# Window attention in two layers: scores computed head by head, tables seeded into the score banks by TensorE, and the order of a step rearranged

### Which function is being tuned?

```python
def layer(x, qkv_w, qkv_b, proj_w, proj_b, scale, table):      # table: mask (A) or bias by head (B)
    xw = windows(group_norm(x, G=32))                          # A: rolled by 3 first
    q, k, v = heads(xw @ qkv_w + qkv_b)                        # 4 heads of 32
    attn = softmax(einsum('whqd,whkd->whqk', q, k) * scale + table)
    out = einsum('whqk,whkd->wqhd', attn, v).reshape(-1, 49, 128) @ proj_w + proj_b
    return x + unwindow(out)
x = layer(x, ..A.., scale=128**-0.5, table=mask)               # 0 or -1e9
x = layer(x, ..B.., scale=32**-0.5, table=rel_bias)
```

### Which lines change?

The scores are computed for one head at a time: 32 rows of channels, 49 columns, 32 matmuls in a step rather than 16 of 64 rows and 98 columns. They come in two passes, the even heads before the attention of `prev` and the odd heads behind it, where TensorE waits for its own even pass. The keys are copied once, into `k_t`, and not twice into `k_pair`. VectorE no longer adds the tables. TensorE writes them into the score banks first, and the scores accumulate onto them: the mask, as a rounded part and a remainder, by four matmuls with an identity (98 columns each, 392 in the last strip of an image), and the bias by two matmuls of 392 columns, whose table holds the rounded part and the remainder in the two halves of its rows. The splits are made once, at the start. The values go to the bank of the keys, so that they wait for the copy of the keys, and the next key projection waits for the copy of the values. The transposes of a step move from the end of TensorE's step to behind the next projections, and for that `probs` exists twice. The order on VectorE, ScalarE and GpSimd changes with it.

```diff
-        v_bank, y_bank = score_banks[:, HP_ORDER[1], :], pt_banks[:, HP_ORDER[0], :]
-        stat_cols = k_bank[:, TOK:TOK + 2]
+        v_bank, y_bank = k_bank, pt_banks[:, HP_ORDER[0], :]
+        stat_cols = q_bank[:, TOK:TOK + 2]
         stat_col = {s: stat_cols[:, i:i + 1] for i, s in enumerate("AB")}
...
-        mask_tab = sb("mask_tab", [128, 2 * PAIRS * N])
+        mask_tab = sb("mask_tab", [128, 2, PAIRS * 2 * N])
+        mask_hi = sb("mask_hi", [128, 2, PAIRS * 2 * N], F32R)
+        mask_lo = sb("mask_lo", [128, 2, PAIRS * 2 * N], F32R)
...
+        bias_round = sb("bias_round", [128, HEADS * N], F32R)
+        bias_parts = sb("bias_parts", [128, HEADS * N], F32R)
+        ident_r = sb("ident_r", [128, 128], F32R)
+        both_halves = sb("both_halves", [128, 128], F32R)
...
-        k_pair = sb("k_pair", [128, WINS, 2, N])
+        k_t = sb("k_t", [128, TOK])
...
+            def split_mask():
+
+                pool.wait_ge(consts_in, 16 * CONSTS)
+                done = in_turn(nc.gpsimd.tensor_copy(mask_hi[:, :, :], mask_tab[:, :, :]))
+                pool.wait_ge(pool_step, done)
+                nc.gpsimd.tensor_tensor(mask_lo[:, :, :], mask_tab[:, :, :], mask_hi[:, :, :].bitcast(F32),
+                                        ALU.subtract).then_inc(mask_split, 1)
...
             def step(u, before, prev, cur, nxt, after):
                 if after is not None and after.strip % STRIPS == 0:
                     publish(after.stream, after.strip // STRIPS)
+                if u == -2:
+                    split_mask()
+                if before is not None:
+
+                    pool.wait_ge(o_hi_done, before.n + 1)
+                    nc.gpsimd.tensor_tensor(o_lo[:, :], o_t[:, :], o_hi[:, :].bitcast(F32), ALU.subtract)\
+                        .then_inc(o_lo_done, 1)
+                if after is not None:
+                    low_part(after)
                 if cur is not None:
                     normalise_probs(cur, 0)
                     normalise_probs(cur, 1)
-                if after is not None:
-                    low_part(after)
-                if prev is not None:
-
-                    pool.wait_ge(o_hi_done, prev.n + 1)
-                    nc.gpsimd.tensor_tensor(o_lo[:, :], o_t[:, :], o_hi[:, :].bitcast(F32), ALU.subtract)\
-                        .then_inc(o_lo_done, 1)
                 at_phase(cur, (SPREAD, PAD), statistics)
...

                 at_least(act, shifted, st.n * 2 + k + 1)
                 hp = HP_ORDER[k]
-                dst = probs[:, 2 * hp:2 * hp + 2].rearrange("p h j k -> p j h k")[:, :, :, 0:N]
+                at_least(act, pt_done, (st.n - 2) * 2 + k + 1)
+                dst = probs[st.n % 2][:, 2 * hp:2 * hp + 2].rearrange("p h j k -> p j h k")[:, :, :, 0:N]
                 nc.scalar.activation(dst, logits[:, hp], ACT.Exp).then_inc(exp_done, 1)

...
-            def copy_keys(st, odd):
+            def copy_keys(st):

                 at_least(act, k_done, st.n + 1)
-                nc.scalar.activation(
-                    k_pair[:, :, odd, :], k_bank[:, 0:TOK].rearrange("p (w k) -> p w k", k=N), ACT.Identity,
-                    bias=b_k_pair[st.stream][:, odd:odd + 1], scale=one_head[:, odd:odd + 1]).then_inc(k_copied, 1)
...
             def step(u, before, prev, cur, nxt, after):
+                if nxt is not None:
+                    copy_keys(nxt)
+                if before is not None:
+                    round_outputs(before)
+                if nxt is not None:
+                    copy_queries(nxt)
                 if prev is not None:
                     copy_probs(prev, 0)
                     copy_probs(prev, 1)
-                for half in range(2):
-                    if cur is not None:
-                        exponentials(cur, half)
-                    if nxt is not None:
-                        copy_keys(nxt, half)
+                if cur is not None:
+                    exponentials(cur, 0)
+                    exponentials(cur, 1)
+                if after is not None:
+                    high_part(after)
                 if nxt is not None:
-                    at_least(act, q_done, nxt.n + 1)
-                    nc.scalar.activation(q_t[:, :], q_bank[:, 0:TOK], ACT.Identity, bias=b_q_scaled[nxt.stream][:, :],
-                                         scale=SCALE[nxt.stream]).then_inc(q_copied, 1)
-                if after is not None:
-                    at_least(act, norm_done, after.n + 1)
-                    nc.scalar.copy(xn_hi[:, :].rearrange("p (w q) -> p w q", q=N), windows_of(xn[after.parity]))\
-                        .then_inc(hi_done, 1)
-                if nxt is not None:
-
-                    at_least(act, v_done, nxt.n + 1)
-                    nc.scalar.copy(v_sb[nxt.n % 3][:, :, :].rearrange("p b c -> p (b c)"), v_bank).then_inc(v_copied, 1)
+                    copy_values(nxt)
                 if prev is not None:
-                    at_least(act, o_done, prev.n + 1)
-                    at_least(act, o_lo_done, prev.n)
-                    for a in range(2):
-                        src = o_banks[:, a, 0:PAIRS * N].rearrange("p (w i j) -> p w i j", i=WS, j=WS)
-                        dst = o_t[:, :].rearrange("p (i w a j) -> p w a i j", w=PAIRS, a=2, j=WS)[:, :, a]
-                        nc.scalar.activation(dst, src, ACT.Identity, bias=b_qkv[prev.stream][:, 2:3])\
-                            .then_inc(o_copied, 1)
+                    take_outputs(prev)
                 at_phase(cur, (MEAN, VAR), stat_copy(act), order="BA")
-                if prev is not None:
-                    at_least(act, o_copied, 2 * prev.n + 2)
-                    at_least(act, y_done, prev.n)
-                    nc.scalar.copy(o_hi[:, :], o_t[:, :]).then_inc(o_hi_done, 1)
...
+            nc.vector.tensor_copy(ident_r[:, :], ident[:, :])
+            for to in (slice(0, WPAD), slice(WPAD, 2 * WPAD)):
+                for of in (slice(0, WPAD), slice(WPAD, 2 * WPAD)):
+                    nc.vector.tensor_copy(both_halves[of, to], ident[of, of])
...

-            def add_table(st, k):
-
+            def row_max(st, k):

                 hp = HP_ORDER[k]
-                at_least(dve, scores_done, st.n * 2 + k + 1)
-                scores = score_logits(hp)
-                if st.stream == "A":
-                    last = int(st.strip % STRIPS == STRIPS - 1)
-                    first = 0 if last else PAIRS - 1
-                    table = mask_tab[:, (last * PAIRS + first) * N:(last + 1) * PAIRS * N]
-                    table = bass.AP(table.tensor, table.offset, [table.ap[0], [N, PAIRS - first], [0, 2], [1, N]])
-                    nc.vector.tensor_tensor(scores[:, first:], scores[:, first:], table, ALU.add).then_inc(biased, 1)
-                else:
-                    if k == 0:
-                        at_least(dve, bias_in, (N + 1) * 16)
-                    table = bias_tab[:, 2 * hp * N:(2 * hp + 2) * N]
-                    table = bass.AP(table.tensor, table.offset, [table.ap[0], [0, PAIRS], [N, 2], [1, N]])
-                    nc.vector.tensor_tensor(scores, scores, table, ALU.add).then_inc(biased, 1)
-
-            def row_max(st, k):
-
-                hp = HP_ORDER[k]
-                at_least(dve, biased, st.n * 2 + k + 1)
+                at_least(dve, scores_done, st.n + 1)
                 nc.vector.tensor_reduce(neg_max[:, hp], score_logits(hp), AX.X, ALU.max, negate=True)\
                     .then_inc(max_done, 1)
...
+            def split_bias():
+
+                dve.wait_ge(bias_in, (N + 1) * 16)
+                nc.vector.tensor_copy(bias_parts[0:WPAD, :], bias_tab[0:WPAD, :]).then_inc(bias_split, 1)
+                nc.vector.tensor_copy(bias_round[WPAD:, :], bias_tab[WPAD:, :]).then_inc(bias_split, 1)
+                dve.wait_ge(bias_split, 2)
+                nc.vector.tensor_tensor(bias_parts[WPAD:, :], bias_tab[WPAD:, :], bias_round[WPAD:, :].bitcast(F32),
+                                        ALU.subtract).then_inc(bias_split, 1)
+
             def step(u, before, prev, cur, nxt, after):
             def step(u, before, prev, cur, nxt, after):
+                if u == BIAS_STEPS + 1:
+                    split_bias()
                 if cur is not None:
-                    sum_probs(cur, 0)
+                    row_max(cur, 0)
+                    row_max(cur, 1)
+                    subtract_max(cur, 0)
+                    subtract_max(cur, 1)
                 if after is not None:
                     normalise(after)
-                if cur is not None:
-                    invert_sums(cur, 0)
-                    sum_probs(cur, 1)
-                    invert_sums(cur, 1)
                 earlier = step_at(u - 3)
                 if earlier is not None and earlier.stream == "A":
                     x1_stats(earlier)
...
                 if cur is not None and cur.stream == "A" and cur.strip + STAT_LEAD < TOTAL:
```

(166 more changed lines are left out.)

### What did one profiled run look like?

One profiled execution on the slowest core, in us unless ns is written; L12 is line 12 of the kernel. 1 busy time (PEld: TensorE's weight loads), 2 busy tenths in 40 slices (PEclk: granted clock), 3 DMA queues, 4 the chain that ended last, 5 costly groups with the idle time before them and its releaser, 6 DMA issues.

```text
span 807.5 us, 37043 instructions; the slowest of 8 cores (804.5 to 807.5 us)
## 1 busy us (share of the span) xinstructions
PE 782.3 (97%) x15568; PEld 701.7 (87%) x15568; DVE 715.4 (89%) x1738; ACT 715.1 (89%) x1570; POOL 489.1 (61%) x642
## 2 busy tenths in 40 slices
PE   4799999999999999999999999999999999999996
PEld 4699899889898998888889898988989899899884
DVE  4789999989999989999999999998988988988884
ACT  0489999999999999999999999999999999999995
POOL 1256576566665666666666666656666566566563
PEclk9699999999999999999999999999999999999997
DMA  8300120011011011111011111000000000001011
GB/s 213 97 3 4 40 57 24 24 44 44 29 44 44 23 44 38 34 44 44 28 43 44 33 35 48 24 13 23 23 13 23 23 13 23 24 29 36 34 42 42
DMA packets 22317, 30.42 MB, mean 38 GB/s; under 512 B 4823, under 2 KB 21128, under 8 KB 22152
## 3 DMA queue, kind: packets, MB, share of 16 engines
q1 hardware_dynamic: 21032, 27.65, 11.3%
q10 hardware_dynamic: 1120, 0.40, 0.2%
HBM read 15.16 MB, written 12.85 MB: 35 GB/s over the span
## 4 chain that ended last, share of the span: by engine, by line
PE 89%; DVE 4%; ACT 3%; DMA 2%; issue 2%; ACTq 0%; POOL 0%; SPq 0%; POOLq 0%; DVEq 0%
PE low_banks L768 24%; PE low_banks L792 16%; PE low_banks L781 14%; PE o_banks L807 11%; PE k_bank L758 3%; PE q_bank L758 3%; PE low_banks L820 3%; PE q_bank L761 3%; PE k_bank L761 3%; PE low_banks L821 3%; PE k_bank L759 3%; PE q_bank L759 3%; PE low_banks L822 3%; DMA ident<-in_ident 1%; ACT probs L498 1%
## 5 line engine op out<-in xcount | busy, mean ns | idle before, releaser
L454 POOL TENSOR_TENSOR probs<-probs,inv_sums 128x392 f32<-128x392 f32 x256 | 212.2, 851 | 231.6 <-DVE inv_sums L701 231.4
L768 PE MATMUL low_banks<-k_pair,q_t 64*49 64x98 f32 x4096 | 213.0, 251 | 1.3 <-ACT q_t L534 1.0
L768 PEld LDWEIGHTS low_banks<-k_pair,q_t 64*49 64x49 f32 x4096 | 182.3, 120 | 20.5 <-issue 2.7
L476 POOL TENSOR_TENSOR o_lo<-o_t,o_hi 128x392 fp32r<-128x392 f32 x128 | 131.8, 1030 | 55.0 <-ACT o_hi L556 55.0
L507 ACT COPY probs_t<-low_banks 128x392 f32<-128x392 f32 x256 | 112.2, 487 | 46.1 <-PE low_banks L781 46.1
L662 DVE TENSOR_TENSOR logits<-low_banks,neg_max 128x392 f32<-128x392 f32 x256 | 143.5, 561 | 4.4
L653 DVE TENSOR_REDUCE neg_max<-low_banks 128x8 f32<-128x392 f32 x256 | 143.4, 560 | 4.4
L498 ACT ACTIVATE probs<-logits 128x392 f32<-128x392 f32 x256 | 138.1, 539 | 5.4 <-DVE logits L662 3.9
L694 DVE TENSOR_REDUCE sums<-probs 128x8 f32<-128x392 f32 x256 | 138.8, 542 | 3.7 <-ACT probs L498 0.8
L781 PE MATMUL low_banks<-ident,probs 113*128 113x113 f32 x1024 | 127.9, 268 | 1.5 <-DVE y_t L678 1.5
L443 POOL TENSOR_TENSOR xn_lo<-xn,xn_hi 128x392 fp32r<-128x392 f32 x128 | 120.7, 943 | 11.0 <-ACT xn_hi L538 11.0
(11 more groups left out here) (108 smaller groups left out, 1303.4 us busy)
## 6 DMA issues: line engine op xcount, KB each, us to landing
out<-y_t SPq DMA_DIRECT2D x64, 196.0 KB, 1.9
xr<-in_x SPq DMA_DIRECT2D x56, 206.5 KB, 2.7
xr<-in_x SPq DMA_DIRECT2D x8, 295.0 KB, 3.2
bias_tab<-in_bias_rev SPq DMA_DIRECT2D x49, 0.8 KB
mask_tab<-in_mask SPq DMA_DIRECT2D x1, 196.0 KB, 5.8
w_qkv_B<-in_qkv_w_B SPq DMA_DIRECT2D x1, 192.0 KB, 6.9
w_qkv_A<-in_qkv_w_A ACTq DMA_DIRECT2D x1, 192.0 KB, 6.1
group_avg<-in_group ACTq DMA_DIRECT2D x1, 64.0 KB, 3.3
```

The costliest lines, as they stand in the source:

```text
L454: nc.gpsimd.tensor_tensor(heads, heads, inv, ALU.mult).then_inc(probs_done, 1)
L476: nc.gpsimd.tensor_tensor(o_lo[:, :], o_t[:, :], o_hi[:, :].bitcast(F32), ALU.subtract)\
L768: last = nc.tensor.matmul(score_banks[half * WPAD:half * WPAD + N, hp, j * 2 * N:(j + 1) * 2 * N], q_t[channels, win * N:(win + 1) * N], k ...
```

### What were the times without the change?

| | |
|---|---|
| time, median of 3 runs | 808.73 us (807.85 to 809.3) |
| profiled execution | 809.31 us, span of its slowest core 807.5 us |
| spans of the 8 cores | 804.5 to 807.5 us |
| granted TensorE clock, mean | 0.984 to 0.99 |
| TensorE matmuls busy | 782.3 us (97%) |
| TensorE weight loads busy | 701.7 us (87%) |
| VectorE busy | 715.4 us (89%) |
| ScalarE busy | 715.1 us (89%) |
| GpSimd busy | 489.1 us (61%) |
| share of TensorE in the chain that ended last | 89% |
| HBM traffic | 35 GB/s over the span |

### What happened to the run time?

New time over old: 1.102, so slower.

| | before | after |
|---|---|---|
| time, median of 10 runs each | 809.26 us (807.85 to 811.13) | 892.18 us (888.79 to 895.0) |
| ratio | | 1.102, 95% interval 1.099 to 1.104 |
| profiled execution, span of its slowest core | 807.5 us | 890.1 us |
| granted TensorE clock, mean by core | 0.984 to 0.99 | 0.947 to 0.961 |
| first key projection starts at | 24.69 us | 28.33 us |

The change made the kernel 83 us slower. The steps carry 127 x (6.62 - 6.01) = 78 us of it and the start 3.6 us. From the page of the kernel after: busy us and share by engine, the granted clock in 40 slices, and the DMA queue that carries instructions (packets, MB, share of 16 engines).

What follows compares the result with a forecast made beforehand. The prediction took TensorE's 5.97 us step as the bound and expected about 5.6 us: -0.35 x 128 = -45 us, with 2 us given back at the start, for 765 us, range 735 to 805.

Steps and rivals of the forecast that it cites:

- TensorE sets the pace, and it has no real gap: TensorE's step: takes 5.97 us, falling without a real gap into its parts; 128 steps are 764 us, start and drain 45.
- The sum: Whole kernel: TensorE's step falls to about 5.6 us, -0.35 x 128 = -45 us, with 2 us given back: 765 us.
- Head-wise scores take about 1.0 us for 1.61: Scores in TensorE's step: 64 instructions of 49 columns take 0.74 to 1.6 us, taken as 1.0, a gain of 0.6.
- Seeds cost 0.3 us: Table matmuls in TensorE's step: bias adds 0.38 us and the mask mostly 4 x 0.05 = 0.2, mean 0.3.
- VectorE and ScalarE shrink and stay off the path: Other engines: VectorE loses 72.9 us of bias adds and the mask's, ScalarE a key copy, 85 us; both off the path.
- The ring of exponential, high part, low part, normalise, transposes and copy: Chain of dependent work across engines: about 5.4 us by its durations, just under the predicted step of 5.6 us.
- The way to the other side, 838 us: Rival: scores stay at 1.6 us, seeds add 0.3, later transposes stall on GpSimd; step 6.2 us; chance of slower 0.11.
- Start: 2 us given back for splitting the mask: Kernel start: splitting the mask into its two parts costs 2 us, once.

### Why was the prediction wrong?

**The main cause of the outcome.** 765 us were forecast for 809, and 892 us were measured. The changed kernel puts 256 short TensorE instructions in a row (64 of even scores, 128 of attention, 64 of odd scores) that pass in 1.65 us; before, the fastest 256 took 5.96 us, but for the drain at the end. TensorE's instructions come in blocks of 16,384 bytes, 256 instructions. Where such a burst uses up a block, TensorE stops until the next is there: 36 to 43 times on each core, 39 to 46 us. The granted clock is at its lower level, 0.5 or 1.2 GHz, for 44 to 72 us on each core between the first steps and the drain, where it was at its upper one throughout before. Steps that ran at it for close to half of their time, with no stop, took 7.32 us and not 5.99, so each us there cost about 0.39, an estimate of 17 to 28 us per core. On the slowest core that is 41 us of stops, about 28 of clock and 5 of waits for GpSimd's remainder of the attention outputs, 74 of the 78 us by which its 127 steps grew. 31 waits that hold nothing, added once to shift the blocks' ends against the steps, moved the time from 868.3 to 923.8 us (one execution each) and the stops from 13 to 26 us per core to 49 to 66. With attention in bfloat16, which takes 64 instructions and not 128 and changes nothing else in the order or the waits, the stops are gone but for one or two per core at most, and the kernel takes 770.5 us, of which shorter attention gives 61 us.

The Trainium skill, "Runtime: NRT & Kernel Launch", section "Instruction fetch mechanics", says that instructions are refilled in 16 KiB blocks of 256 by the engine's own DMA queue while the current block runs. The trace agrees, with 159 transfers of 16,384 bytes. The page also calls the cost of passing a block's end mostly hidden. In the kernel before that is so, at 5.96 us and more for 256 instructions; in the changed one it is not, at 39 to 46 us per core, and the measurement decides.

Point by point:

- **TensorE sets the pace, and it has no real gap.** Right for the kernel before. It was taken over to the kernel after unasked, and this is the step that failed. The sum has no term for a stop or for the lower clock; they and the waits make about 78 of the 127 us between forecast and measurement. It priced the new matmuls by their spacing, 11.6 ns an instruction in attention, and did not ask whether TensorE's instructions can be supplied at that rate for 256 in a row. The trace of the kernel before has no such stretch of fast instructions and no such stop, but it did show both the count of instructions and the transfers that carry them.
- **Head-wise scores take about 1.0 us for 1.61.** Nearly right: 0.55 + 0.54 us, 17 ns an instruction, between attention's 11.6 and the 25 that would have gained nothing. The 1.0 was a choice between these two, so some luck is in it.
- **Seeds cost 0.3 us.** Too low: 0.45 us for the bias and 0.47 for the mask in the trace. The mask's four 98-column matmuls were taken at 0.05 each, by their columns, and start 0.11 apart, more than half of the 0.18 of 392 columns. With the seeds left out the undisturbed step fell from 5.97 to 5.61 us, so their net cost is 0.36 us, and the time by 43 us.
- **The sum, 5.6 us a step.** Wrong even without stops, by 0.37 us a step or 47 of the 127 us. It took 0.05 us off for a wait at the transposes, and these take 0.77 us where they took 0.76. The projections take 0.04 and the values 0.05 us more than before, the output projection 0.03 less. Scores gained 0.52, seeds took 0.45, and the undisturbed step stayed at 5.97 us.
- **VectorE and ScalarE shrink and stay off the path.** Right in kind, and nothing was gained from it. ScalarE's busy time fell by 96 us, near the 85 forecast. VectorE's fell by 27 us only, where 72.9 us of bias adds and 38.7 of mask adds went: its normalisation takes 1121 ns beside a GpSimd instruction and 478 ns without one, and the new order puts them side by side, which costs 69 us of busy time. The order matters for the path too: with all engines' order put back to that before, and the new scores and seeds kept, the step was 6.47 us by a ring through VectorE and the time 890.9 us.
- **The ring of exponential, high part, low part, normalise, transposes and copy takes 5.4 us, just under.** Not contradicted: steps of 5.61 us ran without the seeds, and of 5.53 us with attention in bfloat16.
- **The way to the other side, 838 us, if the scores overlap no better and the later transposes stall.** Its direction is what happened, its mechanism and its size are not: scores did overlap better, and the later transposes did not stall.
- **Start: 2 us given back for splitting the mask.** The first key projection came later by 3.6 us on the slowest core; which part of it the splitting has was not looked into.

What stays open: what brings the half clock. It was not tried without the stops. In the changed kernel 117 of its 127 stretches begin right behind a stop, and it shrinks from 44 to 72 us to 3 to 7 with attention in bfloat16, where the stops are gone. But with the old order it is still 7 to 24 us, where TensorE pauses for VectorE and has next to no stops at the blocks' ends, so other pauses seem to bring it too. And with two satisfied waits ahead of each of attention's matmuls it was about 1120 of 1920 us, with no stop over 0.4 us at all. The Trainium skill, "TensorE: Matmul & The Clock Gate", section "HAM oscillation — how this bites in real kernels", describes a TensorE that waits for data after each burst of matmuls, longer than it pauses here, and starts every next burst at the lower level. The traces here agree that the clock falls after pauses, and show it after pauses of 0.4 to 1.6 us.

### What carries over to other kernels?

Count an engine's instructions, not only their time: find the fastest 256 in a row of TensorE (weight loads, matmuls and waits; a float32 matmul is two of each of the first two), and keep it well over the 2.2 to 2.9 us that pass in the changed kernel from the start of an instruction transfer to the first instruction of its block. In these runs 1.65 us brought 16 to 60 stops per core, by where the blocks' ends fell, and 3.8 us and more brought none to speak of; nothing between was tried. Small matmuls that overlap well are best kept apart by long ones, and a new idle time put down to "issue" at places that wander through the code is read against the instruction's number. A table that TensorE adds for VectorE pays only if TensorE has the time: here it was the engine with none.

### What did the runs show that was not expected?

- The place of the blocks' ends alone is worth 55 us of 870: 868.3 against 923.8 us for the same work in the same order.
- A matmul of 98 columns starts 0.11 us after the one ahead of it, one of 392 columns 0.18 us; a quarter of the columns is not a quarter of the time where each has its own load of 128 columns (0.19 us).
- VectorE's normalisation of 128 x 392 float32 elements took 478 ns where GpSimd did nothing and 1121 ns where a GpSimd instruction ran beside it for most of its time.
- Two waiting instructions, already satisfied, ahead of each of attention's 32 matmuls took it from 0.26 to 7.6 us, 0.11 us for each wait. Ahead of the key projection two such instructions cost nothing that shows (undisturbed steps of 5.98 us with and without them), and four made their step 0.14 us longer and the next 0.03 us shorter.
